# Two transformer layers on one core: the low parts of the second layer's expert weights, subtracted on VectorE instead of GpSimd

## The chip, the core and the metric

One NeuronCore of a Trainium2 chip runs the whole program, which is one launch. The time is the device time of that launch in microseconds, the median of several runs. Lower is better.

## The reference, cut to what matters

The model is two pre-norm layers on x of shape (4, 256, 256), that is 1024 tokens of 256 features. Layer 0 is grouped-query causal attention and a mixture of eight experts with two shared ones. Layer 1 is again attention, and then this, which is where the change lies:

```
logits = x @ Wg.T;  probs = softmax(logits);  rw, sel = top_k(probs, 2);  rw = rw / rw.sum()
base1 = x @ W1.T            # W1, W3: 896 x 256
base3 = x @ W3.T
for k in range(2):          # the two experts that each token chose
    e = sel[:, k]
    x1 = base1 + (A1 of e applied to x) @ B1 of e      # low-rank part of rank 32, 8 experts
    x3 = base3 + (A3 of e applied to x) @ B3 of e
    x2 = silu(x1) * x3
    out += (x2 @ W2.T + (A2 of e applied to x2) @ B2 of e) * rw[:, k]
```

Everything is float32.

## The kernel before

Every float32 product of this part is made of three matmuls on a split. A value v is split into a high part vh (v rounded to the type fp32r, written by ScalarE) and a low part vl = v - vh, and the product is wh.xh + wl.xh + wh.xl. So each weight has to pass through ScalarE (high) and then through a subtraction (low) before TensorE can use it. TensorE does the three as lines L1322, L1323 and L1324 (helper `three`), or as L1815 in the second slot.

The second layer's experts (`ffn1` on TensorE, and the matching loops on the other engines) run over NC = 2 halves of the tokens (c, 512 tokens each) and, inside, over FT1 = 7 slices of the 896 hidden features (f, 128 each). The pass number is it = 7c + f, from 0 to 13 (NIT1 = 14). Each pass needs one slice of weights of 128 x 1536 values, which comes by DMA into W1R (two buffers, by it % 2). ScalarE writes W1H from it and somebody writes W1L. Both are done in two pieces (`W1_PARTS`): piece 0 is columns 0 to 1023 (W1, B1, W3, B3), and piece 1 is columns 1024 to 1535 (W2, A2). Both engines count in one semaphore each, w1_hi and w1_lo, two counts a slice. The slices are read again for the second half of the tokens.

One pass on TensorE, in its written order:

- `first_slot(it)`: `base` for w = 0 and then w = 1, each followed by its first low-rank part, 24 matmuls in all. `base` waits for w1_hi and w1_lo of 2 it + 1, that is for piece 0 of this slice. It also waits until the bank is free: silu1 for w = 0, x2m (the multiplication XM) for w = 1.
- `a2_second_and_down(it - 1)`: 12 matmuls for the pass before (they need the parts XKh and XKl of its second slot and of the sum).
- `second_slot(it)`: 12 matmuls (L1815).
- `a2_first(it)`: 6 matmuls. It waits for piece 1 (w1_hi, w1_lo of 2 it + 2) and for XKh, XKl of the first slot.

In the two passes 7 and 8 there is more between: transposes of the first half's output (`to_tokens`) and, on VectorE, `transposed_add`, four additions into X (L1003), between the work of the first and of the second slot of pass 7.

One pass on VectorE, for each slot k of 0 and 1: XM = SK * PB (L1260), XK = XM * RW (L1268), for k = 1 also XK[2] = XK[0] + XK[1] (L1272), then after ScalarE's XKh the low part XKl (L833). After k = 1 follows the low part of the sum, XKl[2]. At the turn from c = 0 to c = 1 VectorE also makes the low parts AL, the masked sums A2m and sixteen masked copies MAh and MAl.

One pass on ScalarE: SK (silu, L785) and XKh for k = 0, then `w1_high(it + 1, 0)`, then SK and XKh for k = 1, XKh of the sum, then `w1_high(it + 1, 1)`. All its high parts are recorded on L523.

On GpSimd the subtraction is recorded on L385. Slice 0 is done inside the attention of the second layer, and slices 1 to 13 in a loop at the end of GpSimd's program; after the first layer's scatter and the attention it has nothing else to do. SyncE (`ffn1_dmas`) loads slice it into its buffer once w1_hi and w1_lo have reached 2 (it - 1).

```
def w1_low(it, parts=range(2)):          # GpSimd
    for p in parts:
        cl, users, per = W1_PARTS[p]
        pool.wait_ge(sem("w1_hi"), 2 * it + p + 1)
        if it >= 2:
            pool.wait_ge(sem(users), per * (it - 1))
        low(W1L[:, it % 2, cl], W1R[:, it % 2, cl], W1H[:, it % 2, cl], "w1_lo")
```

Of the kernel before, what the change touches and what calls it, by code (L numbers as in the profile page):

```python
# [56 lines left out]
NIT1 = NC * FT1  # L57
# [21 lines left out]
def two_layers(nc, x, wqkv0, bqkv0, wqkv1, bqkv1, wo, bo, wr, w0, we, a13, w1, out):  # L79
# [5 lines left out]
    def sem(name):  # L85
        if name not in sems:
            sems[name] = ctx.enter_context(nc.semaphore(name))
        return sems[name]
# [4 lines left out]
    with ctx:  # L93
# [48 lines left out]
        def at(kb, name, shape, dt=F32):  # L142
            return nc.alloc_sbuf_tensor_at(name, shape, dt, offset=base + int(kb * KB))
# [65 lines left out]
        W1H = at(80, "W1H", [128, 2, 1536], F32R)  # L209
        W1L = at(102, "W1L", [128, 2, 1536], F32R)  # L210
        W1R = at(154.25, "W1R", [128, 2, 1536])
# [13 lines left out]
        def f32(ap):  # L225
            return ap.bitcast(F32)

        def cols(c):
            return slice(c * C, (c + 1) * C)


        W1_PARTS = ((slice(0, 1024), "x3_mm", 2), (slice(1024, 1536), "ad1_mm", 1))

        def xt_bank(n, h, kt):

            return PB[4 + 2 * h + kt if n == 3 else 6 + kt if n == 1 and h == 1 else KT * h + kt]
# [108 lines left out]
        def _(pool):  # L345
# [28 lines left out]
            def ln(n, halves=range(NC)):  # L374

                for h in halves:
                    pool.wait_ge(sem("ln_stats"), 8 * n + 4 * h + 4)
                    g.tensor_scalar(vareps[:, 4 * h:4 * h + 4], meanvar[:, 4 * h:4 * h + 4, 1], EPS, None, ALU.add)\
                     .then_inc(sem("ln_eps"), 1)
                    pool.wait_ge(sem("ln_eps"), 2 * n + h + 1)  # L380
                    g.tensor_tensor(rstd[:, 4 * h:4 * h + 4], vareps[:, 4 * h:4 * h + 4], mhalf[:], ALU.pow)\
                     .then_inc(sem("ln_rstd"), 1)

            def low(dst, src, hi, then):
                g.tensor_tensor(dst, src, f32(hi), ALU.subtract).then_inc(sem(then), 1)  # L385
# [21 lines left out]
            def w1_low(it, parts=range(2)):  # L407
# [7 lines that stand above are left out]
# [95 lines left out]

            ab_low(1)
            ln(3, (1,))
            for it in range(1, NIT1):
                w1_low(it)


        @block.scalar
# [301 lines left out]
        def _(dve):  # L819
# [12 lines left out]
            def low(dst, src, hi, then):  # L832
                v.tensor_tensor(dst, src, f32(hi), ALU.subtract).then_inc(sem(then), 1)  # L833
# [23 lines left out]
            def xt_low(n, halves=range(NC)):  # L857
                for h in halves:
                    for kt in range(KT):
                        dve.wait_ge(sem("xt_hi"), 4 * n + h * KT + kt + 1)  # L860
                        low(XTl[:, kt, cols(h)], xt_bank(n, h, kt)[:], XTh[:, kt, cols(h)], "xt_lo")

            def at_low(h):
                for kt in range(KT):
                    dve.wait_ge(sem("at_hi"), h * KT + kt + 1)
                    low(XTl[:, kt, cols(h)], PB[4 + 2 * h + kt][:], XTh[:, kt, cols(h)], "at_lo")
# [130 lines left out]
            def transposed_add(name, nbase, t0, n, banks, final=None):  # L997

                for i in range(n):
                    if i % 2 == 0:  # L1000
                        dve.wait_ge(sem(name), nbase + i // 2 + 1)
                    src = PB[banks[i // 2]][:, (i % 2) * H:(i % 2) * H + H]
                    v.tensor_tensor(X[:, t0 + i, :], X[:, t0 + i, :], src, ALU.add).then_inc(sem(final), 1)  # L1003
# [93 lines left out]
            for u in range(2 * NIT0):  # L1097
                it, c = u // 2, u % 2
# [109 lines left out]
            def widen(k, c):  # L1208
                v.tensor_copy(PX[:, k, :, :].rearrange("p t (e r) -> p t e r", r=R),
                              pick[:, k, 4 * c:4 * c + 4, :].unsqueeze(3).broadcast_to([128, 4, E, R]))\  # L1210
                 .then_inc(sem("wide_dve"), 1)
# [11 lines left out]
            def lora_masked(c, k, w):  # L1223

                if k == 0 and w == 0:
                    dve.wait_ge(sem("a_lo"), 4 * c + 4)
                    if c:
                        dve.wait_ge(sem("x3_mm"), 2 * FT1 * c)
                dve.wait_ge(sem("spread_in"), 8 * c + (MASK_D if k else MASK_0))
                for et in range(ET):  # L1230
                    m = MSK[:, et, 2 * k, 4 * c:4 * c + 4, :]
                    for dst, src in ((MAh, AH), (MAl, AL)):
                        v.tensor_tensor(dst[:, w, k, et, :], f32(src[:, w, et, :]), m, ALU.mult).then_inc(sem("ma"), 1)  # L1233

            xt_low(3, (0,))
            at_low(1)
            centred_logits(0)
# [12 lines left out]
            for c in range(NC):  # L1250
                for f in range(FT1):
                    it = c * FT1 + f
                    for k in range(2):
                        i = 2 * it + k
                        if i == 2 * FT1 + 1:

                            transposed_add("dt_T1", 0, 0, 4, (6, 7), "x_final")
                        dve.wait_ge(sem("x3_mm"), i + 1)
                        dve.wait_ge(sem("silu1"), i + 1)
                        v.tensor_tensor(XM[:, k, :], SK[:, k, :], PB[1][:], ALU.mult).then_inc(sem("x2m"), 1)  # L1260
                        if i == 0:
                            lora_masked(0, 1, 1)
                        if i % (2 * FT1) == 0:
                            dve.wait_ge(sem("spread_in"), 8 * c + WEIGHTS)
                        dve.wait_ge(sem("x2m"), i + 1)
                        if it:
                            dve.wait_ge(sem("x2s_hi"), it)
                        v.tensor_tensor(XK[:, k, :], XM[:, k, :], RW[:, k, 4 * c:4 * c + 4, :], ALU.mult)\  # L1268
                         .then_inc(sem("x2w"), 1)
                        if k:  # L1270
                            dve.wait_ge(sem("x2w"), i + 1)
                            v.tensor_tensor(XK[:, 2, :], XK[:, 0, :], XK[:, 1, :], ALU.add).then_inc(sem("x2s"), 1)  # L1272
                        if i == 0:
                            centred_logits(1)
                        dve.wait_ge(sem("x2_hi"), i + 1)
                        low(XKl[:, k, :], XK[:, k, :], XKh[:, k, :], "x2_lo")
                        if i == 0:

                            choose1(1)
                            dve.wait_ge(sem("pick"), 4)  # L1280
                            dve.wait_ge(sem("spread_mm"), 8)
                            widen(1, 1)
                    dve.wait_ge(sem("x2s_hi"), it + 1)
                    low(XKl[:, 2, :], XK[:, 2, :], XKh[:, 2, :], "x2s_lo")
                if c == 0:

                    lora_low(1, (0,))

                dve.wait_ge(sem("ad1_mm"), FT1 * (c + 1))
                dve.wait_ge(sem("spread_in"), 8 * c + MASK_1)  # L1290
                def a2_low(et):
                    dve.wait_ge(sem("a2_hi"), ET * c + et + 1)
                    low(A2l[:, et, :], A2m[:, 0, et, :], A2h[:, et, :], "a2_lo")

                for et in range(ET):
                    for k in range(2):
                        v.tensor_tensor(A2m[:, k, et, :], PB[2 + 2 * k + et][:], MSK[:, et, k, 4 * c:4 * c + 4, :], ALU.mult)\  # L1297
                         .then_inc(sem("a2_masked"), 1)
                    if et:
                        a2_low(et - 1)  # L1300
                    dve.wait_ge(sem("a2_masked"), 4 * c + 2 * et + 2)
                    v.tensor_tensor(A2m[:, 0, et, :], A2m[:, 0, et, :], A2m[:, 1, et, :], ALU.add).then_inc(sem("a2_sum"), 1)  # L1302
                a2_low(ET - 1)
                if c == 0:
                    lora_low(1, (1,))
                    lora_masked(1, 0, 0)
                    lora_masked(1, 0, 1)
                    down_output(0)
                    lora_masked(1, 1, 0)
                    lora_masked(1, 1, 1)  # L1310
                else:
                    down_output(1)
# [721 lines left out]
```

## Time and profile before

| what | us |
|---|---|
| median of 3 runs | 726.02 |
| lowest and highest of them | 725.31, 729.67 |
| the profiled execution, its own time | 723.57 |
| its span, first to last instruction | 720.2 |
| TensorE matmuls busy | 663.8 (92% of the span) |
| VectorE busy | 372.6 (52%) |
| ScalarE busy | 275.8 (38%) |
| GpSimd busy | 199.8 (28%) |

The span is what the profile covers; 3.37 us of the profiled execution's own time lie around it. Busy times are sums over instructions. The matmul ends are modelled, so successive matmuls overlap in the listing: what tells TensorE's pace is the distance from one start to the next. The granted TensorE clock is 0.987 of full speed over the span.

### The profile page before, as it was taken

To read this page: it belongs to the slowest core of one execution; us is meant where nothing else is said; L and a number is where in the kernel's file an instruction comes from. 1 tells how busy PE (TensorE), PEld (TensorE's weight loads), DVE (VectorE), ACT (ScalarE), POOL (GpSimd) and SP (SyncE) were. 2 spreads that over 40 slices of the span, in tenths; PEclk is the share of its full clock that TensorE was granted. 3 is DMA by queue.
4 is the path that set the end of the run, shared out by engine and by line. 5 is a ranking of instruction groups with operands and counts; after the bars stand their busy time and mean duration, and the time that the engine had idled before them with its cause. 6 is when DMAs were issued, how large, how long until landed. Compare 5 with 4: busy or idle time off the path is not lost. (4 is left out here: it accounts for less than half of the span.)

```text
span 720.2 us, 10964 instructions
## 1 busy us (share of the span) xinstructions
PE 663.8 (92%) x3985; PEld 484.9 (67%) x3985; DVE 372.6 (52%) x860; ACT 275.8 (38%) x489; POOL 199.8 (28%) x236
## 2 busy tenths in 40 slices
PE   7999978999989999999997999989899998899995
PEld 6656645778756666666676656667578886688873
DVE  7656654743343333333335656858934447844444
ACT  4466645333311112121213476745543333233331
POOL 6223540276102121212123023640223321223210
PEclk9999999999999999999998999999999999999997
DMA  2700047664222121221225000010102121021200
GB/s 81 223 2 2 1 186 297 262 213 143 86 81 45 29 45 31 38 38 31 30 45 189 1 2 3 23 45 0 45 5 84 44 88 44 1 88 44 74 0 29
DMA packets 20594, 48.94 MB, mean 68 GB/s; under 512 B 2368, under 2 KB 13504, under 8 KB 20544
## 3 DMA queue, kind: packets, MB, share of 16 engines
q1 hardware_dynamic: 16464, 43.11, 17.6%
q0 software_dynamic: 4080, 5.15, 4.2%
q8 instruction: 33, 0.54, 0.3%
q14 instruction: 17, 0.14, 0.1%
HBM read 37.82 MB, written 10.43 MB: 67 GB/s over the span
## 5 line engine op out<-in xcount | busy, mean ns | idle before, releaser
L385 POOL TENSOR_TENSOR W1L<-W1R,W1H 128x1024 fp32r<-128x1024 f32 (+1 forms) x28 | 52.2, 1865 | 145.1 <-ACT W1H L523 145.1
L1720 PE MATMUL PB<-WE,XGT 128*128 x184 | 82.9, 593 | 0.4 <-issue 0.4
L892 DVE TENSOR_REDUCE MX<-PB 128x2 f32<-128x512 f32 (+1 forms) x96 | 60.6, 684 | 37.2 <-PE PB L1418 37.1
L498 POOL DMA_INDIRECT total<-RY,out_row x23 | 36.0, 1564 | 154.1 <-DVE RY L1176 154.1
L723 ACT ACTIVATE RHT<-PB 128x512 f32<-128x512 f32 x23 | 13.7, 597 | 140.3 <-PE PB L1763 140.3
L620 ACT ACTIVATE P<-PB 128x512 f32<-128x512 f32 x96 | 52.1, 595 | 23.7 <-PE PB L1495 19.7
L523 ACT ACTIVATE XKh<-XK 128x512 fp32r<-128x512 f32 x42 | 26.6, 633 | 82.8 <-DVE XK L1268 81.5
L1770 PE MATMUL PB<-WE,RHT 128*128 x230 | 55.7, 389 | 0.8 <-ACT RHT L723 0.8
L1260 DVE TENSOR_TENSOR XM<-SK,PB 128x512 f32<-128x512 f32 x28 | 19.2, 686 | 71.8 <-PE PB L1324 38.0
L1720 PEld LDWEIGHTS PB<-WE,XGT 128*128 128x128 f32 x184 | 33.3, 190 | 33.8 <-issue 33.7
L1770 PEld LDWEIGHTS PB<-WE,RHT 128*128 128x128 f32 x230 | 41.8, 190 | 12.5 <-issue 7.7
L432 POOL TENSOR_SCALAR_AFFINE_SELECT P<-P 128x256 f32<-128x256 f32 x64 | 26.8, 422 | 69.1 <-ACT P L620 67.1
L1168 DVE COPY RHT<-PB 128x128 f32<-128x128 f32 x23 | 6.7, 292 | 63.4 <-PE PB L1763 63.4
L1322 PE MATMUL PB<-XKh,W1H 128*128 128x512 f32 x84 | 33.2, 396 | 3.8 <-DVE XKl L833 1.8
L833 DVE TENSOR_TENSOR XKl<-XK,XKh 128x512 fp32r<-128x512 f32 x42 | 29.1, 692 | 12.9 <-ACT XKh L523 12.4
L1324 PE MATMUL PB<-XKl,W1H 128*128 128x512 f32 x84 | 32.8, 390 | 0.0
L1323 PE MATMUL PB<-XKh,W1L 128*128 128x512 f32 x84 | 32.7, 390 | 0.0
L1322 PE MATMUL PB<-XTh,WH 128*128 128x512 f32 x80 | 31.7, 397 | 0.5 <-ACT counts L688 0.5
L385 POOL TENSOR_TENSOR WL<-WR,WH 128x768 fp32r<-128x768 f32 x10 | 18.7, 1872 | 46.2 <-ACT WH L523 46.2
L1324 PE MATMUL PB<-XTl,WH 128*128 128x512 f32 x80 | 31.4, 393 | 0.0
L1323 PE MATMUL PB<-XTh,WL 128*128 128x512 f32 x80 | 31.2, 391 | 0.0
L1103 DVE TENSOR_TENSOR HM<-SG,PB 128x512 f32<-128x512 f32 x20 | 13.7, 687 | 32.1 <-PE PB L1324 24.9
(271 smaller groups left out, 1574.7 us busy)
## 6 DMA issues: line engine op xcount, KB each, us to landing
WE<-in_we SPq DMA_DIRECT2D x16, 960.0 KB, 7.2
W1R<-in_w SPq DMA_DIRECT2D x14, 768.0 KB, 4.3
WR<-in_w SPq DMA_DIRECT2D x10, 384.0 KB, 3.9
slots<-empty SPq DMA_DIRECT2D x1, 2990.0 KB, 12.7
XG<-slots SPq DMA_DIRECT2D x23, 130.0 KB, 2.1
X<-in_x SPq DMA_DIRECT2D x4, 256.0 KB, 4.3
total<-X SPq DMA_DIRECT2D x1, 1024.0 KB, 4.7
X<-total SPq DMA_DIRECT2D x4, 256.0 KB, 3.8
```

What stands on the lines that cost most here:

```text
L385: g.tensor_tensor(dst, src, f32(hi), ALU.subtract).then_inc(sem(then), 1)
L432: g.affine_select(out=v, in_=v, compare_op=ALU.is_ge, fill=0.0, base=0, pattern=[[0, 2], [1, 128]], channel_multiplier=-1).then_inc(sem("z ...
L498: g.indirect_dma_start(out=total0, out_offset=bass.IndirectOffsetOnAxis(ap=out_row[:, i % 4:i % 4 + 1], axis=0), in_=RY[:, i % 2, :], in_o ...
L523: a.activation(dst, src, ACT.Copy).then_inc(sem(then), 1)
L620: a.activation(dst(slot), src, ACT.Exp, scale=D ** -0.5).then_inc(sem("exp"), 1)
L833: v.tensor_tensor(dst, src, f32(hi), ALU.subtract).then_inc(sem(then), 1)
L892: v.tensor_reduce(out_(slot), bank_view(PB[A_BANKS[(2 * unit + slot) % 4]][:]), axis=AX.X, op=ALU.max)\
L1322: mm(out_, wh, xh, start=start, stop=False)
L1323: mm(out_, wl, xh, start=False, stop=False)
L1324: return mm(out_, wh, xl, start=False, stop=stop)
L1720: last = mm(PB[3 * (j % 2) + n][:], XGT[:, j % 2, kt, :], cols_of(ev, kt * WGU + n * 512, 512), start=kt == 0, stop=kt == KT - 1)
L1770: last = mm(PB[7][:, 128:128 + H], RHT[:, i % 2, k, :], cols_of(before, KT * WGU + k * H, H), start=k == 0, stop=k == IT0 - 1)
```

## The change

GpSimd keeps the subtraction for slices 0 and 1. For slices 2 to 13 it moves to VectorE, into the loop over passes: piece 0 of slice it + 1 comes after the low part XKl of the first slot of pass it, and piece 1 after the low part of the sum. These are 12 instructions on 128 x 1024 and 12 on 128 x 512, with the waits that GpSimd had and one more (w1_lo of at least 4, which keeps the order of the count).

```
@@ GpSimd
             ab_low(1)
             ln(3, (1,))
-            for it in range(1, NIT1):
-                w1_low(it)
+            w1_low(1)
@@ VectorE
+            def w1_low(it, p):
+                cl, users, per = W1_PARTS[p]
+                dve.wait_ge(sem("w1_lo"), 4)
+                dve.wait_ge(sem("w1_hi"), 2 * it + p + 1)
+                if it >= 2:
+                    dve.wait_ge(sem(users), per * (it - 1))
+                low(W1L[:, it % 2, cl], W1R[:, it % 2, cl], W1H[:, it % 2, cl], "w1_lo")
...
                         dve.wait_ge(sem("x2_hi"), i + 1)
                         low(XKl[:, k, :], XK[:, k, :], XKh[:, k, :], "x2_lo")
+                        if k == 0 and 2 <= it + 1 < NIT1:
+                            w1_low(it + 1, 0)
...
                     dve.wait_ge(sem("x2s_hi"), it + 1)
                     low(XKl[:, 2, :], XK[:, 2, :], XKh[:, 2, :], "x2s_lo")
+                    if 2 <= it + 1 < NIT1:
+                        w1_low(it + 1, 1)
```

## Rows read from the trace of the kernel before

**Rows 1.** Windows: stretch, us, busy us (count): PE, PEld, DVE, ACT, POOL; clock, DMA share, GB/s

```profile
533.00:597.00 64.00, 64.00 (x281) 52.46 (x280) 28.60 (x42) 23.08 (x36) 18.42 (x10) 1.00 0.19 62
```

**Rows 2.** Timeline of passes 2 and 3: start us, us, engine, line, tiles [idle before]

```profile
540.92 0.69 DVE L1260 TENSOR_TENSOR XM<-SK,PB 128x512 f32<-128x512 f32 x1 [3.38 <-PE PB L1324]
542.90 1.04 ACT L523 ACTIVATE W1H<-W1R 128x1024 fp32r<-128x1024 f32 x1
543.03 0.69 DVE L833 TENSOR_TENSOR XKl<-XK,XKh 128x512 fp32r<-128x512 f32 x1 [0.70 <-ACT XKh L523]
544.02 2.39 POOL L385 TENSOR_TENSOR W1L<-W1R,W1H 128x1024 fp32r<-128x1024 f32 x1 [5.32 <-ACT W1H L523]
546.38 0.69 DVE L1260 TENSOR_TENSOR XM<-SK,PB 128x512 f32<-128x512 f32 x1 [2.66 <-PE PB L1815]
547.54 0.40 PE L1322 MATMUL PB<-XTh,W1H 128*128 128x512 f32 x1
548.49 1.42 DVE L833 TENSOR_TENSOR XKl<-XK,XKh 128x512 fp32r<-128x512 f32 x2
549.09 0.62 ACT L523 ACTIVATE W1H<-W1R 128x512 fp32r<-128x512 f32 x1
553.09 0.40 PE L1322 MATMUL PB<-XKh,W1H 128*128 128x512 f32 x1
553.29 0.69 DVE L1260 TENSOR_TENSOR XM<-SK,PB 128x512 f32<-128x512 f32 x1 [3.38 <-PE PB L1324]
```

**Rows 3.** Groups by form, GpSimd 530 to 704 and VectorE 500 to 720: busy us, mean ns

```profile
L385 POOL TENSOR_TENSOR W1L<-W1R,W1H 128x1024 fp32r<-128x1024 f32 x12 | 28.7, 2392 | 97.4 <-ACT W1H L523 97.4
L385 POOL TENSOR_TENSOR W1L<-W1R,W1H 128x512 fp32r<-128x512 f32 x12 | 15.5, 1295 | 41.5 <-ACT W1H L523 41.5
...
L833 DVE TENSOR_TENSOR XKl<-XK,XKh 128x512 fp32r<-128x512 f32 x42 | 29.1, 692 | 12.9 <-ACT XKh L523 12.4
L1003 DVE TENSOR_TENSOR X<-X,PB 128x256 f32<-128x256 f32 x8 | 2.8, 416 | 0.8 <-PE PB L1351 0.8
```

**Rows 4.** Timeline of pass 7 and the start of pass 8, all engines

```profile
622.08 1.04 ACT L523 ACTIVATE W1H<-W1R 128x1024 fp32r<-128x1024 f32 x1
622.21 0.69 DVE L833 TENSOR_TENSOR XKl<-XK,XKh 128x512 fp32r<-128x512 f32 x1 [0.70 <-ACT XKh L523]
622.82 1.41 DVE L1003 TENSOR_TENSOR X<-X,PB 128x256 f32<-128x256 f32 x4
623.03 0.58 ACT L785 ACTIVATE SK<-PB 128x512 f32<-128x512 f32 x1
...
623.20 2.38 POOL L385 TENSOR_TENSOR W1L<-W1R,W1H 128x1024 fp32r<-128x1024 f32 x1 [22.62 <-ACT W1H L523]
...
624.14 0.68 DVE L1260 TENSOR_TENSOR XM<-SK,PB 128x512 f32<-128x512 f32 x1
624.39 0.39 PE L1324 MATMUL PB<-XKl,W1H 128*128 128x512 f32 x1
624.86 1.28 DVE L1268 TENSOR_TENSOR XK<-XM,RW 128x512 f32<-128x512 f32 x1
625.68 0.47 PE L1322 MATMUL PB<-XTh,W1H 128*128 128x512 f32 x1 [0.91 <-issue]
```

**Rows 5.** Timeline at the turn from the first to the second half

```profile
599.71 0.69 DVE L833 TENSOR_TENSOR AL<-PB,AH 128x512 fp32r<-128x512 f32 x1 [0.31 <-ACT AH L523]
602.76 1.29 DVE L1297 TENSOR_TENSOR A2m<-PB,MSK 128x512 f32<-128x512 f32 x2 [1.45 <-PE PB L1324]
```

**Rows 6.** Timeline ahead of the loop, GpSimd and VectorE at once

```profile
503.82 4.11 POOL L385 TENSOR_TENSOR W1L<-W1R,W1H 128x1024 fp32r<-128x1024 f32 x2 [6.07 <-ACT W1H L523]
...
506.71 1.76 DVE L1233 TENSOR_TENSOR MAl<-AL,MSK 128x512 fp32r<-128x512 f32 x1
```

**Rows 7.** Timeline of the tail, after TensorE's longest wait there

```profile
708.78 0.76 PE L1322 MATMUL PB<-A2h,ABh 128*128 128x512 f32 x1 [4.00 <-DVE A2l L833]
709.34 0.63 PE L1323 MATMUL PB<-A2h,ABl 128*128 128x512 f32 x1
709.77 0.63 PE L1324 MATMUL PB<-A2l,ABh 128*128 128x512 f32 x1
```

## The prediction

> **What bounds the kernel now.** I read the page's first part first: TensorE is busy for 92% of the span and GpSimd for 28% (the table above). An average says nothing of this stage, so next came the windows: from 533 to 597 us, five full passes of the changed loop, TensorE is busy for 64.00 of 64.00 us at the full granted clock, VectorE for 28.60 and GpSimd for 18.42 [rows 1]. The reader is to see that the loop hangs on TensorE alone. A pass lasts from 540.92 to 553.29, the same VectorE instruction in two passes [rows 2], so 12.37 us; its 54 matmuls then start every 0.229 us. The third view was the timeline, read for how early each W1L is ready before the matmul that wants it. Piece 0 of the next slice ends on GpSimd at 544.02 + 2.39 = 546.41, and the first matmul that waits for it starts at 547.54 with no idle time before it [rows 2]: 1.13 us to spare. Making the piece faster gains nothing there. The last view was the list of TensorE's idle times in the loop. Those at the turn of the halves have other causes (VectorE's masked copies and XM); one, at the start of pass 8, is touched by the change.
>
> **The one stall that the subtraction sets.** In pass 7 the last matmul of the first slot's A2 starts at 624.39, and one interval later, at about 624.62 to 624.77, TensorE is free. The next matmul is `base` of pass 8. It starts at 625.68 with 0.91 us of idle time before it, which the profile puts down to "issue" [rows 4]. That name only means that no releaser was found. `base` of pass 8 waits for three things: SK of the second slot, which ends at 623.03 + 0.58 = 623.61; W1H, which ends at 622.08 + 1.04 = 623.12; and W1L, which GpSimd ends at 623.20 + 2.38 = 625.58 [rows 4]. Only the last fits, 0.10 us before the matmul. Why here and in no other pass: VectorE has sixteen masked copies to make before its first XM of the half, so XKh and with it ScalarE's W1H come late against TensorE.
>
> **What the edit removes.** 24 GpSimd instructions, 28.7 + 15.5 = 44.2 us of an engine that has nothing else to do then [rows 3]. By itself this is worth nothing. SyncE's loads of W1R wait for w1_lo, and they will be issued some tenths of a microsecond earlier; a slice is loaded nearly two passes before its use, so nothing hangs on it.
>
> **What it adds, first the price of one piece on VectorE.** No 128x1024 subtraction of float32 runs on VectorE before. The nearest row is the 128x512 one of the same kind, two operands in SBUF, at 692 ns; the 128x256 addition costs 416 ns [rows 3]. So 256 columns cost 276 ns, and 1024 columns 692 + 2 x 276 = 1244 ns, an estimate. Piece 1 has exactly the known shape, 0.69 us. From below the long piece costs at least 0.69 (columns for nothing). From above I take twice the longest 128x512 instruction of two SBUF operands, 1.76 us [rows 6], which makes 3.52. I take 1.24, as the row at 692 ns is the mean of 42 instructions of this very kind in this very loop. VectorE's load in a usual pass grows by 1.24 + 0.69 = 1.93 us, from 28.60 / 64 x 12.37 = 5.5 to 7.5 of 12.37 us.
>
> **The long rows and a rule on them.** While GpSimd's two pieces ran, in 4.11 us where their usual times make 2.39 + 1.30 = 3.69, a masked copy took 1.76 us against 0.69 [rows 3, 6]. And in pass 7 XK takes 1.28 us from 624.86, ending at 626.14, 0.56 us after GpSimd's piece has ended; XM, which reads one operand from PSUM, took 0.68 under the same GpSimd instruction [rows 4]. So two subtractions at once hold each other up when both read two SBUF tensors. The Trainium skill ("SBUF — State Buffer", the section on SBUF's two separate sides) calls this an exclusive lock: a VectorE instruction with two SBUF inputs and a GpSimd instruction can't both have the shared ports, and the second waits for the whole of the first. The trace agrees, with 1.28 us ending 0.56 us after the other. By that rule, and with no GpSimd instruction left in the loop, the added piece never meets the lock and costs its bare time, and XK of pass 7 falls back to 0.69; if the conflict were instead one of VectorE with TensorE or ScalarE, the piece could be as slow as 3.52 us.
>
> **Its place in a usual pass.** W1H's piece 0 ends at 542.90 + 1.04 = 543.94 and XKl at 543.72 [rows 2]. VectorE's piece starts at about 543.98 and ends at 545.22. Queued behind it is XM of the second slot, which TensorE lets go only at 546.38: 1.16 us are left, and W1L is ready 1.2 us earlier than now. Even were XM late, who needs it is `base` for w = 1 some 12 matmuls (2.8 us) after 547.54, and XKl of that slot, now ready before 549.91, is wanted at 553.09 [rows 2]: over 3 us of cover. Piece 1: W1H ends at 549.71, the low part of the sum at 549.91, so the subtraction lies in 549.91 to 550.60, ahead of the XM at 553.29, and it is wanted by A2 of the next pass, later still. Cost 0, hidden by TensorE's work. The code has this same order in each of the passes 1 to 12 but for 6 and 7, which follow.
>
> **Its place at the turn of the halves.** From 602.76 on, VectorE makes the masked sums and copies that TensorE will wait for. Ahead of that, in pass 6, piece 1 of slice 7 comes between the low part of the sum and AL, which waits for ScalarE until 599.71. It takes some 0.3 us of that idle time and pushes AL to about 600.0; the second AL waits for ScalarE once more, and then A2m waits for TensorE 1.45 us until 602.76 [rows 5]. What was pushed is made up before the path begins. Cost 0; without that cover it would be 0.7 us.
>
> **Its place in pass 7.** W1H ends at 623.12, VectorE has been free since 622.90. The piece starts at 623.16 and ends at 624.40; with the usual 0.1 to 0.2 us from a signal to the matmul, `base` of pass 8 could start at 624.55, and TensorE is only free at 624.77. The whole 0.91 us of idle time goes, with 0.2 us to spare. Behind the piece are queued the four additions (1.41 us) and XM. They move from 622.82 to 624.35: XM then starts at 625.7 and ends at 626.4. Who waits for that is `base` for w = 1, twelve matmuls after 624.77, at 627.5: 1.1 us of cover. XK, without the lock, ends at 627.1, the two low parts at 628.5 and 629.1, and A2 of the second slot wants them 24 matmuls after 624.77, at 630.3. Piece 1 of slice 8 follows till 629.8, and XM of pass 8, now at 631.50, would be released at 630.6. All are in time, so the next thing late after the stall is nothing.
>
> **The sum.** The profiled execution: 723.57 - 0.91 + 0 + 0 = 722.66 us, or a span of 719.3. It lay 2.45 us under the median of the runs; taken off the median, the same 0.91 gives 725.1 us. With the long piece at its bounds: up to 1.47 us for it (624.62 less 623.16) the gain stays 0.91; at GpSimd's 2.39 it is 0; at 3.52 pass 8 starts 1.15 us later than now, 727.2 us. In a usual pass the piece would then end at 547.50, still just before 547.54.
>
> **The rivals.** (1) No gain: the wait before pass 8 is not W1L's, or is replaced by one of equal length; 726.0 us. For it speaks the word "issue" on the row, against it the 0.10 us between GpSimd's end and the matmul. (2) Slower: the piece on VectorE takes longer than 2.39 us, since VectorE in its order can't begin anything behind it; place: pass 7, 727.2 at 3.52 us; from 3.6 us on each usual pass starts late too, and each 1 us above costs 12 us, so 4.2 us would give about 735. Only the two slowed rows speak for it, and their cause has left the loop. (3) A lower TensorE clock. After 4.00 us without work, successive matmuls in the tail start 0.43 us apart [rows 7], where 0.23 is usual in the loop; a pass of 54 at that level would cost 11 us, giving 737. It needs an idle time of that order in the loop, and after 0.91 us the pace of 0.23 stayed. (4) The edit does not take effect, or VectorE gets more back from the lock than XK's 0.59 us: XK is not awaited until 631.3, so this moves nothing on the path; 724.5 at the best.
>
> **How the numbers follow.** Full gain 0.75, at 725.1. Rival 1: 0.13. Rival 2: 0.06, of which 0.02 above 1%. Rival 3: 0.02. Rival 4 and things not seen: 0.04, half of them faster by over 1%. A measurement of this kernel can tell about 1%, 7.3 us, from no change; the 0.91 us are an eighth of that and will be seen in the trace at most. The three runs before lie between 725.31 and 729.67, and the profiled one at 723.57; a median of so few can move by 2 us either way. The range takes that around 725.1 and reaches up to rival 2's 727.2 and a little beyond: 723.0 to 728.0.
>
> **What would show it.** Right: W1L from the helper `low` in VectorE's list, 12 of 128x1024 at 1.22 to 1.26 us; the distance of two passes still 12.37 us; no idle time of TensorE at the start of pass 8; XK of pass 7 at 0.69 us; XM of that pass about 1.5 us later; A2m at the turn still released by TensorE. Wrong: any TensorE idle time ended by VectorE's W1L, a long piece above 1.5 us, or the 0.91 us still there.

## The result and the profile after

The changed kernel takes 722.33 us, the median of 20 runs (719.55 to 727.58), against 726.83 us for 20 runs of the kernel before (722.70 to 729.78). The ratio is 0.9954, with a 95% interval of 0.9934 to 0.9974. By the ratio that is 3.3 us less, where 0.91 was forecast; the two medians lie 4.5 us apart and the two means 3.6. The median also lies 0.7 us below the forecast's lower end, 723.0 us. The profiled executions don't show such a gain at all: the span is 720.4 us after and was 720.2 before. So there is something to explain on both sides.

First the stall, in the timeline of all engines from pass 7 to pass 8 after the change (start, duration, engine, line, tiles, idle before it). VectorE's helper is now on line 832, ScalarE's on 522, and `three` on 1333 to 1335.

```profile
622.22 0.68 DVE L1267 TENSOR_TENSOR XM<-SK,PB 128x512 f32<-128x512 f32 x1
...
624.25 1.04 ACT L522 ACTIVATE W1H<-W1R 128x1024 fp32r<-128x1024 f32 x1
624.38 0.69 DVE L832 TENSOR_TENSOR XKl<-XK,XKh 128x512 fp32r<-128x512 f32 x1 [0.70 <-ACT XKh L522]
...
625.38 1.23 DVE L832 TENSOR_TENSOR W1L<-W1R,W1H 128x1024 fp32r<-128x1024 f32 x1 [0.31 <-ACT W1H L522]
...
626.52 1.41 DVE L1002 TENSOR_TENSOR X<-X,PB 128x256 f32<-128x256 f32 x4
626.55 0.39 PE L1335 MATMUL PB<-XKl,W1H 128*128 128x512 f32 x1
...
626.78 0.40 PE L1333 MATMUL PB<-XTh,W1H 128*128 128x512 f32 x1
...
627.85 0.68 DVE L1267 TENSOR_TENSOR XM<-SK,PB 128x512 f32<-128x512 f32 x1
...
628.56 0.69 DVE L1275 TENSOR_TENSOR XK<-XM,RW 128x512 f32<-128x512 f32 x1
```

These answer to [rows 4]. The distances below start at the first XM of pass 7, and at the second XM of pass 6. Before the change, in VectorE's timeline, these were:

```profile
595.87 0.69 DVE L1260 TENSOR_TENSOR XM<-SK,PB 128x512 f32<-128x512 f32 x1 [2.66 <-PE PB L1815]
...
620.04 0.68 DVE L1260 TENSOR_TENSOR XM<-SK,PB 128x512 f32<-128x512 f32 x1
```

The piece on VectorE starts 0.09 us after ScalarE's W1H has ended and takes 1.23 us. It ends at 626.61, before TensorE is free, and `base` of pass 8 follows 0.23 us after the last A2 matmul, with no idle time. Before, that distance was 625.68 - 624.39 = 1.29 us. So 1.06 us are gone there, and start to start from XM of pass 7 to this matmul it is 4.56 us in place of 5.64. The price is paid beside the path, that is, where TensorE does not wait for it: the second XM of pass 7 comes 5.63 us after the first, not 4.10.

A usual pass, in the timeline of VectorE and ScalarE for passes 2 and 3 after the change, answers to [rows 2]:

```profile
545.08 1.05 ACT L522 ACTIVATE W1H<-W1R 128x1024 fp32r<-128x1024 f32 x1
545.21 0.69 DVE L832 TENSOR_TENSOR XKl<-XK,XKh 128x512 fp32r<-128x512 f32 x1 [0.70 <-ACT XKh L522]
546.21 1.22 DVE L832 TENSOR_TENSOR W1L<-W1R,W1H 128x1024 fp32r<-128x1024 f32 x1 [0.31 <-ACT W1H L522]
...
548.56 0.69 DVE L1267 TENSOR_TENSOR XM<-SK,PB 128x512 f32<-128x512 f32 x1 [1.12 <-PE PB L1826]
...
552.01 0.68 DVE L832 TENSOR_TENSOR W1L<-W1R,W1H 128x512 fp32r<-128x512 f32 x1
```

XM of the second slot still waits for TensorE, now 1.12 us in place of 2.66: the long piece has used 1.54 us of idle time, and no more than that. The windows and the groups of VectorE from 530 to 704 us (columns as in [rows 1] and [rows 3]) say the same of the whole loop.

```profile
535.20:599.20 64.00, 64.00 (x281) 52.43 (x280) 37.74 (x52) 23.05 (x36) 0.00 (x0) 1.00 0.19 62
```

```profile
L1275 DVE TENSOR_TENSOR XK<-XM,RW 128x512 f32<-128x512 f32 x25 | 17.3, 692 | 0.9
...
L832 DVE TENSOR_TENSOR W1L<-W1R,W1H 128x1024 fp32r<-128x1024 f32 x12 | 14.7, 1225 | 3.8 <-ACT W1H L522 3.8
...
L832 DVE TENSOR_TENSOR W1L<-W1R,W1H 128x512 fp32r<-128x512 f32 x12 | 8.2, 684 | 0.0
```

TensorE is again busy for all of 64 us with the same 281 matmuls. At the turn of the halves, from the second XM of pass 6 to the first of pass 7 it is 622.22 - 598.05 = 24.17 us, exactly as before (620.04 - 595.87): the short piece ahead of AL costs nothing there. A2m still waits 1.45 us for TensorE, the number of [rows 5]:

```profile
604.95 1.29 DVE L1308 TENSOR_TENSOR A2m<-PB,MSK 128x512 f32<-128x512 f32 x2 [1.45 <-PE PB L1335]
```

Why, then, is the span no shorter? In this one execution TensorE's granted clock dropped to 0.50, the lower of its two levels (1.2 GHz), twice between 88 and 106 us, for 3.4 us each, where the two kernels have the same instructions. Each drop began while TensorE had no work: the first in a wait of 0.90 us for GpSimd's P, the second in one of 2.67 us for VectorE's XTl. The window from 80 to 110 us, first before and then after the change, shows it in the clock:

```profile
80.00:110.00 30.00, 22.16 (x224) 14.04 (x221) 17.02 (x44) 14.08 (x27) 14.04 (x22) 1.00 0.36 139
```

```profile
80.00:110.00 30.00, 23.34 (x216) 14.66 (x216) 16.28 (x43) 13.45 (x26) 13.95 (x22) 0.89 0.33 129
```

This put everything behind it late: XM of pass 7 was at 620.04 and is at 622.22, 2.18 us later, long before the first changed effect. By XM of pass 8 the lag is 1.03 us. The tail takes back most of the rest, again by the clock. From its first A2h matmul to the copy DT behind them the same work took 5.50 us at a clock of 0.50 before, and 4.62 us at 0.63 after:

```profile
708.78:714.28 5.50, 5.46 (x12) 3.77 (x12) 1.15 (x3) 0.64 (x2) 0.00 (x0) 0.50 0.00 0
```

```profile
709.80:714.42 4.62, 4.58 (x12) 3.34 (x12) 1.15 (x2) 0.63 (x1) 0.00 (x0) 0.63 0.00 0
```

That leaves about 0.2 us, the difference of the two spans. So one profile of each is not enough to compare spans of this kernel; distances inside one stage are.

### The profile page after: what moved, and what is told of

It reads as the page before. It is cut to its first block and busy times, and to the rows that moved or that the text cites. A ratio compares the mean times of both kernels' runs of the same rounds, so it can differ in the third digit from the quotient of the medians.

```text
span 720.4 us, 10964 instructions
## 1 busy us (share of the span) xinstructions
PE 664.0 (92%) x3985; PEld 484.9 (67%) x3985; DVE 393.6 (55%) x884; ACT 275.8 (38%) x489; POOL 155.8 (22%) x212
## 5 line engine op out<-in xcount | busy, mean ns | idle before, releaser
L1146 DVE TENSOR_TENSOR RH<-RS,PB 128x512 f32<-128x512 f32 x23 | 15.8, 688 | 20.9 <-ACT RS L708 20.9
```

## What varies from run to run

Every run has a span and a mean granted clock. Over all kernels here with several runs, the span falls by 4.1 us for each 0.01 of clock (the slope of a common line through the deviations from each kernel's mean). The first 20 runs of the changed kernel lie between clocks of 0.974 and 0.993, which is 7.8 us. Below, "span at 0.985" (also "at equal clock") is the mean of span + 410 x (clock - 0.985), with its standard error. The time outside the span is the run's time less its span. The runs were made on several chips, and the kernel before differs between them by 0.5 us at equal clock (721.70 beside the first four experiments, 722.06 to 722.26 elsewhere), so a kernel is best compared with the runs of before beside it.

| kernel | runs | mean clock | span at 0.985 | outside, mean (range) |
|---|---|---|---|---|
| before, beside the first four experiments | 26 | 0.9817 | 721.70 ± 0.12 | 2.95 (2.05 to 3.66) |
| changed, first result | 20 | 0.9838 | 720.89 ± 0.14 | 1.75 (1.70 to 1.80) |
| changed again (e1_again) | 12 | 0.9793 | 720.91 ± 0.21 | 1.74 (1.70 to 1.79) |
| one piece moved (e2_one_piece) | 9 | 0.9836 | 720.34 ± 0.20 | 2.00 (1.93 to 2.08) |
| all but one moved (e3_all_but_one) | 12 | 0.9824 | 721.71 ± 0.15 | 1.75 (1.70 to 1.94) |
| before, beside e5 to e8 | 11 | 0.9822 | 722.18 ± 0.23 | 2.93 (2.43 to 3.51) |
| e8_early_and_copy | 6 | 0.9878 | 717.71 ± 0.25 | 1.76 (1.73 to 1.78) |
| before, beside e9 and e10 | 23 | 0.9837 | 722.06 ± 0.16 | 3.10 (2.04 to 3.66) |
| waits added on VectorE (e9_padded) | 12 | 0.9804 | 722.28 ± 0.21 | 2.09 (2.05 to 2.13) |
| before as a change (e10_before_itself) | 12 | 0.9817 | 722.18 ± 0.19 | 3.25 (2.43 to 3.76) |
| before, beside e11 and e12 | 12 | 0.9808 | 722.26 ± 0.20 | 2.83 (2.07 to 3.65) |
| waits added on GpSimd (e11_gpsimd_padded) | 9 | 0.9820 | 722.36 ± 0.18 | 1.79 (1.71 to 1.89) |
| changed, waits on GpSimd (e12_after_padded) | 4 | 0.9885 | 721.43 ± 0.37 | 1.96 (1.94 to 1.99) |

## The experiments

**The changed kernel again.** No edit.

> The changed kernel again, unaltered, with five rounds. Of the 3.3 us that the ratio gives (0.9954 of 726.8), the traces show 1.1 at the start of pass 8. Theory A (the rest is the TensorE clock, which drops for 3.4 us at a time at places that have nothing to do with the change): at equal granted clock the spans of the two kernels differ by 0.9 to 1.2 us, and the time outside the span is the same for both, 1.7 us. Theory B (the change itself also shortens what lies around the span, as 3.37 us before against 1.73 after suggest): the kernel before has about 3.4 us outside its span in every run, and the ratio is again 0.994 to 0.997.

The ratio came out as 0.9996 (0.9973 to 1.0020), the median as 725.95 us against 725.92. At equal clock the spans differ by 721.70 - 720.91 = 0.79 us, with a standard error of about 0.24, and the time outside the span by 2.95 - 1.74 = 1.21 us. Together this is 2.0 us, 0.28%. The mean clock was 0.0024 lower than that of the kernel before, which takes 1.0 us back. The means, 726.01 and 725.01, differ by the 1.0 us that is left; the medians happen not to. In the first result the sum was the other way: 3.3 us are the same 2.0 us and a little more, which fits clocks that happened to be higher (no clock is known for the 20 runs of before there). So the 2.0 us lie between what the two ratios say. Theory A holds for the span (0.79 is a little under its 0.9 to 1.2, by less than its error) and fails for what is around it; B is right there, though its 3.4 us in every run are really 2.05 to 3.66.

**One piece alone, and all but that one.** The pieces are shared out between the engines as follows; VectorE's pieces wait for the pieces before them, so that the common count stays in order.

```
e2: GpSimd:  for it in range(1, NIT1):
                 for p in range(2):
                     if (it, p) != (FT1 + 1, 0): w1_low(it, (p,))
    VectorE: w1_low(8, 0) in pass 7, nothing else
e3: GpSimd:  w1_low(1); w1_low(FT1 + 1, (0,))
    VectorE: all others
```

> One piece alone is on VectorE, piece 0 of slice 8; the 25 others from slice 1 on stay on GpSimd. Theory A (the only stall that the subtraction set is the one before pass 8): no idle time of TensorE there, pass 8 starts as in the changed kernel, and the time is that of the changed kernel within 0.3 us at equal clock. Rival (the gain comes from GpSimd being quiet through the loop, or from a shorter GpSimd program): it keeps the span and the time outside it of the kernel before but for 1.1 us at most, and comes out about 2 us slower than the changed kernel.

> All moved pieces are on VectorE but that one, piece 0 of slice 8, which GpSimd does. Theory A: the idle time of 0.9 us before pass 8 is back, ended by GpSimd's piece, and the time is that of the kernel before within 0.3 us at equal clock. Rival (a quiet GpSimd): it keeps 2 us or more of the gain.

The timeline of e3 at the start of pass 8:

```profile
624.46 0.63 ACT L523 ACTIVATE XKh<-XK 128x512 fp32r<-128x512 f32 x1 [6.86 <-DVE XK L1276]
...
626.12 2.38 POOL L385 TENSOR_TENSOR W1L<-W1R,W1H 128x1024 fp32r<-128x1024 f32 x1 [115.53 <-ACT W1H L523]
...
627.77 1.27 DVE L1276 TENSOR_TENSOR XK<-XM,RW 128x512 f32<-128x512 f32 x1
...
628.60 0.47 PE L1334 MATMUL PB<-XTh,W1H 128*128 128x512 f32 x1 [0.91 <-issue]
```

and of e2:

```profile
621.91 0.63 ACT L525 ACTIVATE XKh<-XK 128x512 fp32r<-128x512 f32 x1 [6.86 <-DVE XK L1278]
...
623.58 1.23 DVE L835 TENSOR_TENSOR W1L<-W1R,W1H 128x1024 fp32r<-128x1024 f32 x1 [0.31 <-ACT W1H L525]
...
625.00 0.39 PE L1334 MATMUL PB<-XTh,W1H 128*128 128x512 f32 x1
```

One GpSimd instruction brings the whole stall back, 0.91 us as before and with the same 0.10 us between its end and the matmul, and one VectorE instruction takes it away. From the start of XKh to that matmul it is 4.14 us in the kernel before and in e3, and 3.06 and 3.09 us in the changed kernel and in e2. In span at 0.985, e3 equals the kernel before (721.71 against 721.70), and e2 is even 0.57 us below the changed kernel on the same chip, two standard errors, which I leave open. A quiet GpSimd is worth nothing in the span. The ratios are 0.9964 (0.9941 to 0.9986) for e2 and 0.9978 (0.9957 to 0.9999) for e3.

**A busy GpSimd.** The changed kernel, and at the end of GpSimd's program:

```
for it in range(2, NIT1):
    for p in range(2):
        pool.wait_ge(sem("w1_hi"), 2 * it + p + 1)
        for n in range(2 - p):        # each waits for the one before
            g.tensor_tensor(ABR[:, 0:512], f32(ABh[:, 0:512]), f32(ABh[:, 512:1024]), ALU.subtract)
```

> The changed kernel, and GpSimd is given 36 subtractions of 128x512 from SBUF to SBUF, which nothing uses, released at the same moments as VectorE's pieces (two beside piece 0, one beside piece 1). If two instructions with two SBUF inputs exclude each other, VectorE's long piece stays at 1.24 us where it starts first and takes up to 2.5 us where GpSimd's does, XK or the sums behind it take 1.3 to 1.9 us instead of 0.69, and XM with its PSUM operand stays at 0.69. If they don't exclude each other, all stay at 0.69 and 1.24. The time outside the span says whether a GpSimd at work near the end lengthens it: 3.4 us if so, 1.7 if not.

The groups of VectorE from 533 to 704 us, then a piece of GpSimd's timeline, and then the first piece of the loop on VectorE and on GpSimd:

```profile
L844 DVE TENSOR_TENSOR W1L<-W1R,W1H 128x1024 fp32r<-128x1024 f32 x12 | 27.2, 2263 | 3.8 <-ACT W1H L534 3.8
...
L844 DVE TENSOR_TENSOR W1L<-W1R,W1H 128x512 fp32r<-128x512 f32 x12 | 21.6, 1799 | 0.0
L1287 DVE TENSOR_TENSOR XK<-XM,RW 128x512 f32<-128x512 f32 x25 | 20.4, 816 | 0.9
L1279 DVE TENSOR_TENSOR XM<-SK,PB 128x512 f32<-128x512 f32 x25 | 17.1, 686 | 19.2 <-PE PB L1347 13.4 <-PE PB L1838 5.7
```

```profile
547.56 3.52 POOL L523 TENSOR_TENSOR ABR<-ABh 128x512 f32<-128x512 f32 x2 [5.32 <-ACT W1H L534]
553.62 1.29 POOL L523 TENSOR_TENSOR ABR<-ABh 128x512 f32<-128x512 f32 x1 [2.54 <-ACT W1H L534]
```

```profile
533.24 1.22 DVE L844 TENSOR_TENSOR W1L<-W1R,W1H 128x1024 fp32r<-128x1024 f32 x1 [0.31 <-ACT W1H L534]
...
533.32 3.66 POOL L523 TENSOR_TENSOR ABR<-ABh 128x512 f32<-128x512 f32 x2 [22.19 <-ACT W1H L534]
```

VectorE's pieces go from 1.225 and 0.684 us to 2.263 and 1.799, and GpSimd's pair, 2 x 1.29 us alone, takes 3.52. XM, with an operand in PSUM, stays at 0.686. So the two exclude each other: 1.80 is nearly the sum of 0.68 and 1.29, and GpSimd's 1.29 beside it is no longer than alone, where a shared rate would have made it longer. Who starts first keeps its time. In 23 of the 24 pieces GpSimd started 0.01 to 0.04 us ahead, and the mean of 2.263 is eleven pieces of about 2.36 and one of 1.22. That one, at 533.24, started 0.08 us ahead of GpSimd and kept its bare time, as expected, and GpSimd's pair took 3.66. XK behind the piece took about 1.0 us in a usual pass, not the 1.3 to 1.9 expected: it starts when most of GpSimd's second instruction is over. The stall before pass 8 is back with 0.89 us, 0.11 us after the end of VectorE's piece of 2.36, and no usual pass got longer. The single run took 724.58 us at a clock of 0.983, and its time outside the span stayed at 1.78 us with GpSimd at work to pass 12.

**The price of the piece, doubled and tripled.** For piece 0, ahead of the subtraction that signals:

```
+                if p == 0:
+                    for _ in range(n):            # n = 1 in e5, 2 in e6; each waits for the one before
+                        chain(v.tensor_tensor(W1L[..], W1R[..], f32(W1H[..]), ALU.subtract))
+                    settle()
```

> The changed kernel with piece 0 subtracted twice into the same place, the second one signalling: the price of the long piece goes from 1.23 to about 2.5 us. By the working of the prediction the stall before pass 8 comes back, with 623.2 + 2.5 against GpSimd's 2.38 at 0.9 to 1.2 us, and no usual pass gets longer: 12.37 us from XM to XM of the first slot, with XM of the second slot up to 0.3 us late. Rival 2 in a strong form (any delay of XM in VectorE's order reaches TensorE): usual passes get longer by the 0.3 us or more, 3 us over the loop.

> The same with three subtractions, each waiting for the one before, about 3.8 us for piece 0. The working says that the limit in a usual pass is W1L ready before the first matmul of the next pass, 3.6 us after W1H; so each usual pass gets 0.2 to 0.5 us longer (12.6 to 12.9 us), and pass 8 starts 2.2 to 2.5 us late. If the limit is nearer, at the release of XM of the second slot (2.4 us after W1H), the passes get 1.4 us longer.

TensorE's timeline of e5 at the start of pass 8, then two rows of e6 from the starts of usual passes, and VectorE's rows ahead of the first of them:

```profile
626.90 0.47 PE L1337 MATMUL PB<-XTh,W1H 128*128 128x512 f32 x1 [1.01 <-issue]
```

```profile
552.52 0.47 PE L1337 MATMUL PB<-XTh,W1H 128*128 128x512 f32 x1 [0.18 <-issue]
...
565.30 0.47 PE L1337 MATMUL PB<-XTh,W1H 128*128 128x512 f32 x1 [0.18 <-issue]
```

```profile
548.67 2.48 DVE L1242 TENSOR_TENSOR W1L<-W1R,W1H 128x1024 fp32r<-128x1024 f32 x2 [0.31 <-ACT W1H L522]
551.19 1.23 DVE L832 TENSOR_TENSOR W1L<-W1R,W1H 128x1024 fp32r<-128x1024 f32 x1
```

With two subtractions, 2.48 us from the first's start to the last's end, the stall is back at 1.01 us, slightly more than under GpSimd's 2.38, and a usual pass keeps its length. XM of the second slot is then no longer released by TensorE but follows the pieces at once, 0.05 us late (4.07 us after XKh instead of 4.02), and nothing waits for it; the single run took 723.21 us. With three, 3.75 us, a usual pass takes 565.30 - 552.52 = 12.78 us, 0.41 more than 12.37, which lies in the range of 0.2 to 0.5. XM, 1.3 us late by then, would have made it more if it were the limit. So it is W1L's own arrival that decides, from 3.75 - 0.41 = 3.34 us on, as the working had it, and not the XM queued behind it. Pass 8 begins 5.51 us after XKh of pass 7, 2.45 later than in the changed kernel, also as expected; the single run took 732.55 us.

**A version that beats both.** Once the stall of the subtraction is gone, VectorE's chain at the turn and in the tail is what TensorE waits for. A2m needs only the A2 matmuls, but waits for the six down matmuls behind them. e7 signals between the two, and e8 also lets ScalarE make the copy DT of the second bank in the first half:

```
-                    a2(it, 1)
+                    last = a2(it, 1)
+                    if it % FT1 == FT1 - 1:
+                        last.then_inc(sem("a2_done"), 1)
...
-                dve.wait_ge(sem("ad1_mm"), FT1 * (c + 1))
+                dve.wait_ge(sem("a2_done"), c + 1)
... e8 only, VectorE:
-                    down_output(0)
... e8 only, ScalarE, after its own copy of PB[6]:
+                if c == 0:
+                    a.activation(DT1[:, 1, cols(c)], PB[7][:], ACT.Copy).then_inc(sem("dt_dve1"), 1)
```

> The changed kernel, and in the last pass of each half TensorE signals the end of the A2 matmuls before it makes the six down matmuls, so that VectorE can start the masked sums six matmuls (1.37 us) earlier. If VectorE is what TensorE waits for at the turn and in the tail, the start of pass 7's second slot and the tail's first A2h matmul each come 1.4 us earlier, 2.8 us in all (the wait of 4.0 us in the tail becomes 2.6). At the turn it may be less, since AL ends at about the time at which the sums could start.

> The same, and in the first half the copy of the second output bank, which stands in VectorE's row of masked copies, is made by ScalarE, idle then: 0.60 us less on VectorE before XM of pass 7. In sum 3.0 to 3.4 us less than the changed kernel at equal clock, so a ratio to the kernel before of 0.991 to 0.994. If the masked copies are not on the path, the copy brings nothing.

VectorE's timeline of e8, the second XM of pass 6 and the first of pass 7, and then the tail:

```profile
597.43 0.69 DVE L1269 TENSOR_TENSOR XM<-SK,PB 128x512 f32<-128x512 f32 x1 [1.12 <-PE PB L1827]
...
619.62 0.68 DVE L1269 TENSOR_TENSOR XM<-SK,PB 128x512 f32<-128x512 f32 x1
...
697.25 0.69 DVE L1269 TENSOR_TENSOR XM<-SK,PB 128x512 f32<-128x512 f32 x1 [2.66 <-PE PB L1827]
...
701.87 1.29 DVE L1310 TENSOR_TENSOR A2m<-PB,MSK 128x512 f32<-128x512 f32 x2 [1.09 <-PE PB L1336]
```

The turn takes 22.19 us in place of 24.17: 1.38 us by the signal (e7 has 22.79) and 0.60 by the copy. In the tail A2m starts 4.62 us after XM, not 5.99, so 1.37 us less. The signal was expected to give 2.8 us in all and gave 2.75, and with the copy the three sum to 3.35, at the upper end of the 3.0 to 3.4 expected against the changed kernel. e7 had one run, of 721.28 us, at a clock of 0.981. e8 took 718.16 us, ratio 0.9888 (0.9858 to 0.9917), better than the 0.991 to 0.994 expected. At equal clock its span is 722.18 - 717.71 = 4.5 us below the kernel before of its chip; the distances account for 1.08 + 1.38 + 0.60 + 1.37 = 4.4 of them. The rest of the ratio is 1.2 us outside the span and a mean clock higher by 0.0056, worth 2.3 us, in only six runs. The changed kernel did not run beside e8 on its chip, so that difference rests on the distances.

**What lies outside the span.** e9 puts three satisfied waits, `dve.wait_ge(sem("w1_lo"), 4)`, at each of the 24 places in VectorE's loop of the kernel before. e10 is the kernel before, unaltered. e11 puts 72 satisfied waits into GpSimd's loop of the kernel before. e12 is the changed kernel with 96 satisfied waits at the end of GpSimd's program.

> The kernel before, with 72 waits that are already satisfied put into VectorE's loop where the change puts its pieces, and nothing else. The time outside the span was 2.05 to 3.66 us (mean 2.95) in 26 runs of the kernel before and 1.70 to 1.80 in 32 of the changed one. If that difference comes from the length of VectorE's program, it falls to 1.7 to 2.0 here, and the span at clock 0.985 stays at 721.7. If it comes from GpSimd's program, it stays at 2.1 to 3.7.

> The kernel before, handed in as if it were a change. If the time outside the span belongs to the program, it is 2.0 to 3.7 us here too and the ratio is 1.000 within 0.002. If it belongs to the way in which the reference runs are made, it is 1.7 to 1.8 here, and the ratio is about 0.998 without any change.

> The kernel before with 72 satisfied waits on GpSimd in place of VectorE. With them on VectorE the time outside the span was 2.05 to 2.13 us in 12 runs, against 2.43 to 3.76 in 12 runs of the kernel before. If what counts is VectorE's program, it stays at 2.4 to 3.8 here; if any other layout of the code does it, it is 1.7 to 2.1 here too. The span at clock 0.985 stays at 721.7 to 722.2 either way.

> The changed kernel with 96 satisfied waits at the end of GpSimd's program, which gives it back the length it had. If GpSimd's shorter program is what lowers the time outside the span, it goes back to 2.4 us or more; otherwise it stays at 1.7 to 1.8. The span at clock 0.985 stays at 720.9.

The kernel before has 2.43 to 3.76 us outside its span also in the place of a changed kernel, so it is a property of the program. Its ratio to itself there is 1.0021 (1.0000 to 1.0042): 1.5 us of difference without any change, as the clock was 0.0020 lower in these runs. The first result's ratio is only about twice as far from 1, so alone it would be weak evidence for so small a gain. With waits that do nothing the time outside the span falls to 2.05 to 2.13 on VectorE and to 1.71 to 1.89 on GpSimd, and neither changes the span at equal clock (722.28 and 722.36 against 722.06 and 722.26). Their ratios are 1.0004 (0.9982 to 1.0025) and 0.9982 (0.9969 to 0.9994). The changed kernel with GpSimd's program made long again keeps 1.94 to 1.99, at a ratio of 0.9926 (0.9902 to 0.9949) in four runs with a mean clock 0.0077 higher than beside them. So it is neither VectorE's length alone nor GpSimd's, and it needs no moved work: programs made longer by satisfied waits and the shorter changed one all have 0.9 to 1.2 us less than the kernel before beside them. That it is the layout of the code is a guess. What does it, and whether it lies ahead of the first instruction or behind the last, stays open; the trace begins and ends with the span.

## Why the prediction was right, and what it missed

- **What bounds the loop: right.** Usual passes are TensorE's, 64.00 of 64.00 us busy before and after. A long piece of up to two subtractions cost them nothing, and 23 pieces less on GpSimd gained nothing in the span (e3).
- **The one stall: right, and shown.** The word "issue" hid GpSimd's W1L. One instruction switches it on (e3) and off (e2).
- **Its size: a term measured in the wrong way.** The 0.91 us are the idle time as listed, from the modelled end of one matmul to the start of the next. What was lost is start to start: 1.29 us against 0.23, so 1.06. After the idle time the first two matmuls are also 0.31 apart, not 0.23. The gain from XM to `base` is 1.08 us, and to XM of pass 8 it is 1.15 (11.46 us before, 10.31 after).
- **The price of the piece: right.** 1.225 us against the 1.24 worked out, and 0.684 against 0.69. It started 0.05 us later than I put it, which the 0.2 us to spare held; the bounds of 0.69 and 3.52 were far too wide once the cause of the slow rows was known.
- **The lock, and the rule named with it: right.** XK of pass 7 is at 0.69, from 1.28, and e4 brings the slow instructions back at will. The Trainium skill ("SBUF — State Buffer", its section on two separate sides) has it as an exclusive lock held for the whole instruction; the trace of e4 agrees, with 1.80 us for 0.68 behind 1.29, and 1.22 where VectorE started first.
- **Its cover: right.** XM of pass 7 moved by 1.53 us (forecast 1.5), the turn by 0.00 us, and in a usual pass 1.12 us were left (forecast 1.16).
- **The sum: its step "723.57 less 0.91" was incomplete.** It took the 3.37 us around the span as fixed. It is not: it fell by 1.2 us on average, an effect of unknown cause that edits without work have as well. With 1.08 in place of 0.91 and these 1.2 the sum is 2.3 us, so 723.7 from the 726.02 that the working started from, or 724.5 from the 726.83 of all 20 runs; the runs at equal clock say 2.0. The first ratio's 3.3 us lie above that, and e1's almost nothing below, mostly by the clock that each lot of runs was granted. The first median, 722.33, is below the range's lower end of 723.0, and the median of the same kernel in e1, 725.95, is inside. How near the first time came to 725.1 was thus partly luck, and its size was not what the working said.
- **The rivals.** "No gain" falls with e2 and e3. "Slower" decides at the place and near the price given. At 2.48 us the stall is back at 1.01. Above 3.34 us each pass gets longer, where 3.6 was said: the working let the matmul follow the piece at once, but it starts 0.10 us after it, and the piece starts 0.05 us later. So the bound's 3.52 us would have cost about 0.2 us in each usual pass too, more than its 727.2 held. The lower clock in the loop did not come. But its condition, an idle time near 4.00 us, was too narrow: the two drops between 88 and 106 us began in waits of 0.90 and 2.67 us. Of the fourth, XK's 0.59 us came back and bought nothing: `base` follows the last A2 matmul at 0.23 us.

## What to carry to other kernels

Ask of a moved instruction not how much work the engine loses or gains, but in which pass somebody waits for its result; here 23 of 24 were worth nothing, and one, at the place where all else was late, was worth 1.1 us. Where a stall has no releaser named, list every wait of the stalled instruction with the end of each, and take its size from start to start. When a change is worth less than the scatter, compare distances inside a stage and spans at equal clock, look at the time outside the span apart, and test with an edit that does no work whether it alone does the same.

## What the runs showed of the hardware beyond this

- The spans of the changed kernel's first 20 runs spread over 8.0 us with their granted clock (0.974 to 0.993), 4.1 us for each 0.01; at equal clock their standard deviation is 0.6 us.
- The time around the span was 2.04 to 3.76 us over all runs of the kernel before and 1.70 to 2.13 of all its variants, also of those that differ from it by satisfied waits alone (e9, e11).
- In pass 7 VectorE starts on its piece 0.09 us after ScalarE's write has ended. In the kernel before, TensorE starts there 0.10 us after GpSimd's has.
